# Mixer of an audio tower: scores and retention on 32x32 tiles of TensorE

**Profiler page.** One profiled execution on the slowest core, in us unless ns is written; L12 is line 12 of the kernel. 1 busy time (PEld: TensorE's weight loads), 2 busy tenths in 40 slices (PEclk: granted clock), 3 DMA queues, 4 the chain that ended last, 5 costly groups with the idle time before them and its releaser, 6 DMA issues.

```text
span 507.0 us, 10950 instructions
## 1 busy us (share of the span) xinstructions
PE 322.7 (64%) x2552; PEld 255.6 (50%) x2553; DVE 289.1 (57%) x1357; ACT 250.3 (49%) x718; POOL 254.0 (50%) x303
## 2 busy tenths in 40 slices
PE   0000168772786767675132089999999999993661
PEld 0000135451665456454132079999999999981110
DVE  0998897857267877865543613333333333332895
ACT  1370124341664557525322066777777767762563
POOL 3433432187316585585775615655556555551332
PEclk9999998886579797896655569999999999996877
DMA  6978790012000010010011212221212222116422
GB/s 249 342 287 337 270 334 22 17 32 53 1 1 22 21 42 12 33 43 12 32 42 43 85 42 58 57 58 55 58 57 55 62 57 57 53 38 202 154 59 83
DMA packets 35160, 44.81 MB, mean 88 GB/s; under 512 B 5631, under 2 KB 29356, under 8 KB 33086
## 3 DMA queue, kind: packets, MB, share of 16 engines
q1 hardware_dynamic: 28080, 33.39, 19.8%
q0 software_dynamic: 5344, 10.57, 6.5%
q10 hardware_dynamic: 1710, 0.57, 0.8%
HBM read 33.34 MB, written 11.62 MB: 89 GB/s over the span
## 4 chain that ended last, share of the span: by engine, by line
PE 40%; DVE 19%; POOL 15%; issue 10%; DMA 7%; DVEq 4%; ACT 4%; SPq 1%; ACTq 0%; POOLq 0%
PE pscore L1134 15%; PE bank L1122 13%; DVE xring L682 7%; POOL routed L395 5%; POOL hsel L387 5%; PE pscore L1132 2%; DVE prob L743 2%; POOL rstd L375 2%; DVE stats L710 2%; PE bank L977 2%; DMA xring<-x 2%; DMA routed<-xrow,pos 2%; PE bank L1114 2%; DMA hsel<-x,index 1%; PE pscore L1156 1%
## 5 line engine op out<-in xcount | busy, mean ns | idle before, releaser
L454 POOL DMA_INDIRECT pairs<-yslot,dest x71 | 77.1, 1085 | 39.4 <-issue 37.3
L590 ACT ACTIVATE hid<-bank,w_now 128x128 f32<-128x128 f32 x284 | 81.2, 368 | 28.8 <-PE bank L1122 28.8
L1134 PE MATMUL pscore<-w_s,hid 128*128 x568 | 82.7, 289 | 0.0
L1122 PE MATMUL bank<-xT,w_now 128*128 128x128 f32 x568 | 77.0, 279 | 0.0
L395 POOL DMA_INDIRECT routed<-xrow,pos x64 | 62.9, 982 | 22.5 <-issue 17.5
L1134 PEld LDWEIGHTS pscore<-w_s,hid 128*128 128x128 f32 x568 | 69.2, 192 | 4.8
L1122 PEld LDWEIGHTS bank<-xT,w_now 128*128 128x128 f32 x568 | 70.7, 196 | 0.3 <-ACT xT L582 0.2
L375 POOL TENSOR_TENSOR rstd<-var,halves 128x4 f32<-128x4 f32 (+1 forms) x24 | 29.7, 1237 | 70.3 <-DVEq L945 30.3
L682 DVE CUSTOM_DVE_ANT_0 xring<-xring,tokw 128x128 f32<-128x128 f32 x208 | 55.2, 330 | 11.7 <-DMA xring<-x 11.7
L909 DVE COPY w_now<-w_s 128x516 f32 x71 | 30.5, 429 | 45.3 <-issue 45.3
L923 DVE COPY yslot<-pscore 128x128 f32<-128x128 f32 x71 | 20.7, 292 | 52.3 <-PE pscore L1134 52.3
(11 more groups left out here) (176 smaller groups left out, 623.4 us busy)
## 6 DMA issues: line engine op xcount, KB each, us to landing
xring<-x SPq DMA_DIRECT2D x16, 1024.0 KB, 7.9
xin<-routed SPq DMA_DIRECT2D x71, 65.0 KB, 1.8
w_s<-L_ffn_W SPq DMA_DIRECT2D x16, 256.0 KB, 6.4
xring<-pairs SPq DMA_DIRECT2D x8, 512.0 KB, 7.5
out<-prob SPq DMA_DIRECT2D x8, 256.0 KB, 2.3
pairs<-yslot,dest POOLq DMA_INDIRECT x71, 2.4
routed<-xrow,pos POOLq DMA_INDIRECT x64, 2.3
cst<-consts SPq DMA_DIRECT2D x1, 712.0 KB, 12.8
```

The source lines that it names most:

```text
L454: nc.gpsimd.indirect_dma_start(out=pairs, out_offset=bass.IndirectOffsetOnAxis(ap=dest[:, u:u + 1], axis=0), in_=yslot[:, u, :], in_offset ...
L590: nc.scalar.activation(hid[:, u % 2, c, :], bank[2 + u % 2][:, c * P:(c + 1) * P], ACT.Gelu_apprx_tanh, bias=w1_now[:, u % 2, HID + c:HID ...
L1122: last = pe.matmul(bank[2 + u % 2][:, c * P:(c + 1) * P], w1_now[:, u % 2, c * P:(c + 1) * P], xT[:, u % 2, :], start=True, stop=True)
L1134: last = pe.matmul(dst, hid[:, u % 2, c, :], w2_s[:, ds(e, 1), c, :].rearrange("p a d -> p (a d)"), start=False, stop=(c == HC - 1))
```

**Timings so far.**

| what | value |
|---|---|
| time, median of 3 runs | 506.98 us (506.63 to 507.83) |
| profiled execution, its own time | 509.02 us |
| span of the profile | 507.0 us |
| granted TensorE clock, mean | 0.849 |
| TensorE matmul busy | 322.7 us (64%), 2552 instructions |
| VectorE busy | 289.1 us (57%), 1357 instructions |
| ScalarE busy | 250.3 us (49%) |
| GpSimd busy | 254.0 us (50%) |

**Reference program.**

```python
h = tok_ref(x, W, b)                                  # (128, 32, 128)
xn = layernorm(h)
# retention, 8 heads of 16, T = 32
scores = einsum('bhtd,bhsd->bhts', q, k) / sqrt(16)
out = einsum('bhts,bhsd->bhtd', scores * decay[None], v)   # decay is causal
normed = group_norm(out)                              # per token and head
h = h + silu(xn @ W_G + normed) @ W_O
h = h + ffn_ref(layernorm(h), ...)                    # router, top 2 of 8, W1, gelu, W2
```

**Change tried.** The scores are made for each sequence and pair of heads by itself: keys and queries of 32 tokens, one 32x32 tile of TensorE each, 64 matmuls a group in place of 16. All scores of a group fit in four banks, so VectorE multiplies them with the decay in one instruction a group, not four, and the decay constant shrinks to 32 columns a head. The retention contracts over 32 tokens for each sequence and head, 128 matmuls a group of 16 columns each in place of 32 of 128 columns, and writes with tokens in the partitions, straight to where the square and the norm read it. The copy of the retention result, its turn and the padded values are gone. `prob` and the values have two buffers. The hardware loop of the mixer is unrolled in all engines.

```diff
@@ mix_schedule
-            for i in range(-2, 3):
-                step(i)
-            with eng.Fori(3, G - 2) as i:
-                step(i)
-            for i in range(G - 2, G + 3):
+            for i in range(-2, G + 3):
                 step(i)
@@ ScalarE
-                if here(i - 1):
-                    act.wait_ge(s_ret, i)
-                    nc.scalar.activation(retT[:, :, :].rearrange("p a b -> p (a b)"), ps_ret[:, :], ACT.Copy).then_inc(s_retc, 1)
...
-                    for odd in range(2):
-                        nc.scalar.activation(vpad[:, :, odd, :].rearrange("p t (h e d) -> p t h e d", e=2, d=DH)[:, :, :, odd, :],
-                                             heads[:, :, :, odd, :], ACT.Copy).then_inc(s_vc, 1)
+                    nc.scalar.activation(values[:, i % 2, :, :].rearrange("p t d -> p (t d)"), ps_a[:, :], ACT.Copy).then_inc(s_vc, 1)
@@ VectorE
-            def probs(g, r):
-                dve.wait_ge(s_sc, g * 2 + r + 1)
-                for t in (2 * r, 2 * r + 1):
-                    nc.vector.tensor_tensor(prob[:, t, :, :].rearrange("p (j i) n -> p j (i n)", i=2), pscore[:, :, t % 2, :],
-                                            decay, ALU.mult).then_inc(s_prob, 1)
+            def probs(g):
+                dve.wait_ge(s_sc, g + 1)
+                nc.vector.tensor_tensor(prob[:, g % 2, :, :, :], pair_scores,
+                                        decay.unsqueeze(2).to_broadcast([P, 4, GT, 2 * T]), ALU.mult).then_inc(s_prob, 1)
@@ TensorE
-            def scores(g, r):
-                for t in (2 * r, 2 * r + 1):
-                    for j in range(4):
-                        last = pe.matmul(pscore[:, j, t % 2, :], kT[32 * j:32 * j + 32, t * P:(t + 1) * P],
-                                         qeo[32 * j:32 * j + 32, t, :, :].rearrange("p i n -> p (i n)"),
-                                         start=True, stop=True)
+            def scores(g):
+                for t in range(GT):
+                    for b in range(4):
+                        rows = slice(T * b, T * b + T)
+                        tokens = slice(t * P + T * b, t * P + T * b + T)
+                        for j in range(4):
+                            heads = slice(32 * j, 32 * j + 32)
+                            last = pe.matmul(pair_scores[rows, j, t, :], kT[heads, tokens], qeo[heads, t, :, rows],
+                                             start=True, stop=True)
                 last.then_inc(s_sc, 1)
-            def retention(g, r):
-                pe.wait_ge(s_prob, g * GT + 2 * r + 2)
-                for t in (2 * r, 2 * r + 1):
-                    for j in range(4):
-                        for odd in range(2):
-                            last = pe.matmul(ps_ret[32 * j:32 * j + 32, t * P:(t + 1) * P], vpad[:, t, odd, 32 * j:32 * j + 32],
-                                             prob[:, t, 2 * j + odd, :], start=(odd == 0), stop=(odd == 1))
-                if r == 1:
-                    last.then_inc(s_ret, 1)
+            def retention(g):
+                pe.wait_ge(s_prob, g + 1)
+                for t in range(GT):
+                    for h in range(HEADS):
+                        for b in range(4):
+                            rows = slice(T * b, T * b + T)
+                            last = pe.matmul(ps_a[rows, t * D + h * DH:t * D + (h + 1) * DH],
+                                             prob[rows, g % 2, h // 2, t, h % 2 * T:(h % 2 + 1) * T],
+                                             values[rows, g % 2, t, h * DH:(h + 1) * DH], start=True, stop=True)
+                last.then_inc(s_ret, 1)
@@ TensorE, step(i)
-                    scores(i, 0)
+                    scores(i)
...
                 if here(i - 1):
-                    pe.wait_ge(s_retc, i)
-                    if here(i):
-                        pe.wait_ge(s_vc, i * 2 + 2)
-                    turn(ps_a, retT, s_tret)
+                    pe.wait_ge(s_vc, min(i + 1, G))
+                    retention(i - 1)
```

More of the change, by code:

```diff
@@ L50 @@
 RING = 5
-C_MASK, C_ID = 0, HEADS * P
+C_MASK, C_ID = 0, HEADS * T
 C_PAR = C_ID + P
@@ L70, in constants @@
     s, t = p[:, None], p[None, :]
-    seen = (s // T == t // T) & (t >= s)
+    later = np.arange(T)[None, :] - (p % T)[:, None]
     for h in range(HEADS):
         gamma = 1.0 - 2.0 ** (-5.0 - h)
-        c[:, C_MASK + h * P:C_MASK + (h + 1) * P] = np.where(seen, gamma ** np.maximum(t - s, 0), 0.0)
+        c[:, C_MASK + h * T:C_MASK + (h + 1) * T] = np.where(later >= 0, gamma ** np.maximum(later, 0), 0.0)
     c[:, C_ID:C_ID + P] = np.eye(P)
@@ L114, in program @@
         cst = sb("cst", [P, C_ALL])
-        decay = cst[:, C_MASK:C_MASK + HEADS * P].rearrange("p (j n) -> p j n", j=4)
+        decay = cst[:, C_MASK:C_MASK + HEADS * T].rearrange("p (j n) -> p j n", j=4)
         ident = cst[:, C_ID:C_ID + P]
@@ L148, in program @@
         kT = sb("kT", [P, GN])
-        vpad = sb("vpad", [P, GT, 2, D])
-        retT = sb("retT", [P, GT, P])
-        prob = sb("prob", [P, GT, HEADS, P])
+        values = sb("values", [P, 2, GT, D])
+        prob = sb("prob", [P, 2, 4, GT, 2 * T])
         square = sb("square", [P, GN])
@@ L215, in program @@
         yfin = sb("yfin", [P, GT, D])
-        part1, part2 = [th, retT], [xhat, yfin]
+        part1, part2 = [th, ln], [xhat, yfin]
         y, yw = [act_s, pre], [normw, gate]
         nm4, minus4 = sb("nm4", [P, 2, GT]), sb("minus4", [P, 2, GT])
-        yo = prob[:, 0].rearrange("p (a t) d -> p a t d", a=2)
+        yo = prob[:, 0].rearrange("p (a t) h n -> p a t (h n)", a=2).rearrange("p a t (j d) -> p a (t j) d", d=D)
         stats3 = sb("stats3", [P, GT, 6])
@@ L223, in program @@
         pscore = ps("pscore", [P, 4, 2, 2 * P])
+        pair_scores = pscore[:, :, 0, :].rearrange("p j (t n) -> p j t n", t=GT)
         ps_ret, ps_a, ps_b, ps_c = bank
@@ L235, in program @@
         s_b1t, s_b1 = sem("s_b1t"), sem("s_b1")
-        s_scoreA, s_prod, s_zero = sem("s_scoreA"), sem("s_prod"), sem("s_zero")
+        s_scoreA, s_prod = sem("s_scoreA"), sem("s_prod")
         s_stat1, s_rs1, s_nm1, s_ln = sem("s_stat1"), sem("s_rs1"), sem("s_nm1"), sem("s_ln")
@@ L240, in program @@
         s_qc, s_kc, s_vc, s_gc = (sem(n) for n in ("s_qc", "s_kc", "s_vc", "s_gc"))
-        s_sc, s_prob, s_ret, s_retc, s_tret = (sem(n) for n in ("s_sc", "s_prob", "s_ret", "s_retc", "s_tret"))
+        s_sc, s_prob, s_ret = (sem(n) for n in ("s_sc", "s_prob", "s_ret"))
         s_sq, s_gvar = sem("s_sq"), sem("s_gvar")
@@ L369, in _ @@
         def _(pool):
-            nc.gpsimd.memset(vpad[:, :, :, :], 0.0).then_inc(s_zero, 1)
             nc.gpsimd.memset(halves[:, :], -0.5).then_inc(s_half, 1)
@@ L517, in step @@
                     act.wait_ge(s_g, i + 1)
-                    heads = ps_a[:, :].rearrange("p (t h e d) -> p t h e d", t=GT, e=2, d=DH)
-                    if isinstance(i, int) and i == 0:
-                        act.wait_ge(s_zero, 1)
-                    for odd in range(2):
-                        nc.scalar.activation(vpad[:, :, odd, :].rearrange("p t (h e d) -> p t h e d", e=2, d=DH)[:, :, :, odd, :],
-                                             heads[:, :, :, odd, :], ACT.Copy).then_inc(s_vc, 1)
+                    nc.scalar.activation(values[:, i % 2, :, :].rearrange("p t d -> p (t d)"), ps_a[:, :], ACT.Copy).then_inc(s_vc, 1)
                     nc.scalar.activation(hn2[:, ds(i * GT, GT), :].rearrange("p a b -> p (a b)"), ps_b[:, :], ACT.Copy).then_inc(s_gc, 1)
@@ L528, in step @@
                 if here(i - 1):
-                    act.wait_ge(s_tret, i)
+                    act.wait_ge(s_ret, i)
                     if here(i - 2):
@@ L761, in step @@
                 if here(i):
-                    probs(i, 0)
+                    probs(i)
                 if here(i - 2):
@@ L819, in step @@
                     head_variances(i)
-                if here(i):
-                    probs(i, 1)
                 if here(i - 3):
@@ L1002, in step @@
                     if here(i - 1):
-                        pe.wait_ge(s_prob, i * GT)
-                    scores(i, 0)
+                        pe.wait_ge(s_prob, i)
+                    scores(i)
                 if here(i - 3):
@@ L1009, in step @@
                     turn(ps_b, xhat, s_t3)
-                if here(i - 1):
-                    retention(i - 1, 1)
                 if here(i):
@@ L1069, in step @@
                               start=False, stop=True).then_inc(s_rank, 1)
-                if here(i):
-                    pe.wait_ge(s_prob, i * GT + 2)
-                    scores(i, 1)
                 if isinstance(i, int) and i == 1:
@@ L1082, in step @@
                     pe.matmul(ps_c[:, :], wq_s[:, :], lnT[:, :], start=True, stop=True).then_inc(s_q, 1)
[L1083 to L1089, removed]
             pe.wait_ge(s_cst, 16)
```

**After the run.** Slower: a run takes 3.0% more time than it did.

The changed kernel takes 522.89 us (median of 4 runs, 520.66 to 525.1) against 507.4 us before: 3.0% slower, ratio 1.0301 (95% interval 1.0249 to 1.0354). The profiled execution took 520.66 us with a span of 518.8 us.

A forecast was written before the change was run, and what follows sets the result against it. TensorE's in-order chain was to set the step, 22.1 us against 20.5: +8 us over five steady steps, +3 for the last retention, -4 for the first steps, -2 for loop branches, so +5 us: 512 us, 80% range 496 to 528.

The forecast's parts named there:

- the forecast rise of 5 us: Whole kernel: +8 us steady steps, +3 us last retention steps, -4 us first two steps, -2 us missing loop branches.
- a small record costs 25 to 35 ns, so that TensorE gets 3 to 7 us more a group: TensorE's scores and retention: 128 and 256 records a group, 9.6 to 13.4 us added against 6.5 us removed.
- The bounds: Nearest measured TensorE records: retention 35 ns, scores 72 ns, small bf16 products about 25 ns, an estimate.
- with records of 20 ns or less the kernel ends near 495 us: Rival: independent 32x32 tiles overlap, TensorE's step is under 19 us, VectorE's saving counts every step; chance of faster 0.36.
- VectorE's saving: Mixer: three of four decay products removed, each 1.22 us on VectorE, 3.6 us a group; counts every step in the rival.
- all of it is one in-order chain, with TensorE's step at 22.1 us against 20.5: Middle mixer steps: other products, unavoidable waits, scores and retention in one TensorE chain, 11 + 11.1 us at 29 ns.
- the other products at 9.5 us a step: TensorE's products in a step besides scores and retention, estimated at about 9.5 us, plus about 1.5 us of waits.
- The edges: First two steps give back about 4 us, last retention's steps add about 3 us, missing loop branches give about 2 us.

The follow-up runs named there:

- The narrow kernel: Kernel before, each score product streaming 64 columns in place of 256, each retention product 32 in place of 128: 509.68 us against 508.61, ratio 1.0025.

**Why the prediction was right, and where it was not.**

Forecast were 512 us in 496 to 528, slower with 0.57; measured 522.89 us. The side was right and the range held; the forecast rise of 5 us was a third of the measured one, and several terms were wrong in opposite directions, so that the range held in part by luck.

**The main cause.** The retention of the changed kernel, 128 small products a group in 5.4 us from its first to its last (3.5 of work, a gap of 1.29, 0.62 of work), stands in one in-order row of TensorE between the product of the head norm and the output product, and that row is in the loop that sets each step. Only a turn of 0.63 us stood there before, whereas the old retention was in two halves at the start and the end of the step. This costs 5.3 us a step (1.72 to 7.02 us from the copy of the values to the output product); VectorE gives back 2.2 us (10.16 to 7.99 us), and the step goes from 20.5 to 23.9 us. With a quarter of the retention alone, all else as changed, the kernel took 497.5 us in place of 522.9. With spare products put into TensorE's waits it took 520.8 us, and with four more a group inside retention 534.9 and 530.7 us: 9.9 to 14.1 us more for products worth about 13.8 (32 of 0.43 us each, an estimate from the 0.87 us that two in a row took at a granted clock of 1.00). So it is shown that time in retention counts in full or nearly so. About half of its price there, or somewhat more, is the granted clock of 0.50 and a gap, and not the products themselves. The changed kernel took 8.28 us from the start of retention to the add behind the output product, where the kernel before took 2.20 us from the turn (161.10 to 163.30): 6.08 us more. One group of the kernel with spare products inside retention had a clock of 1.00 and no gap, and took 7.05 us with four spare products in it, 1.7 to 2.5 us (0.43 or 0.63 us each). That leaves 4.5 to 5.3 us, an estimate from one group: 2.3 to 3.1 of the 6.08 us for retention on the chain, and 3.8 to 2.9 us for the clock of 0.50 and the gap.

**That a small record costs 25 to 35 ns, so that TensorE gets 3 to 7 us more a group: wrong.** (A float32 product stands in the profile as two records: 1024 products of retention as x2048.) A record cost 14.3 ns of busy time in retention and 13.3 ns in scores, 5.4 us a group together, 1.1 us less than leaves. All of that saving is in the scores; retention takes 29.3 us over the eight groups where retention and its turn took 29.0. The bounds came from rows of products with 128 and 256 columns or from full-array bf16 ones, and none of them has small tiles in all rows and columns of the array. (For the bf16 ones I also took off a latency of 0.17 us; one of them, 8 columns wide, lasts 0.166 us in the trace of the kernel before, L1066.) The two records of one float32 product of retention are 28.6 ns together, with their weight loads alongside.

**That with records of 20 ns or less the kernel ends near 495 us: wrong, and it is the more useful miss.** The condition held and the kernel was 3% slower. I had priced TensorE by busy time, and not asked where in the step the new work stands. Nor had VectorE's saving the worth that I gave it there: with retention cut to a quarter GpSimd's scatters held the middle steps at 20.1 to 20.3 us, where the kernel before had 19.5 to 20.4.

**That all of it is one in-order chain, with TensorE's step at 22.1 us against 20.5: right in kind.** The middle steps took 23.0 to 23.7 us, and their chain of waits does run through TensorE. I reached 22.1 with small products twice too dear and full ones too cheap, and the two errors partly cancelled.

**Not foreseen: the clock.** I took the other products at 9.5 us a step, about what they take at a granted clock of 1.00: their rows there add up to 9.3 us (4.82 from 196.87 to 202.57 in the kernel with the waits filled, 4.45 from 161.59 to 166.24 in the kernel before). In the changed kernel they ran mostly at 0.50 (0.64 in the mean of a middle step, 0.83 before): value product 2.08 us where 1.05 had been measured at 1.00, output product 1.92 us where 1.09 had been. The kernel before with a quarter of the columns in scores and retention, the same instructions otherwise, had 0.67. The clock is the reason why TensorE's busy time rose although its list of work shrank. Of the 3.5 us that a step grew, it took at least 1.15 us on the chain: the turn and the output product behind retention last 2.86 us to the add at a granted clock of 0.50, and lasted 1.71 us at 1.00. Together with the gap it took 2.9 to 3.8 us of the way from retention to the add, the estimate above; its share of that through retention is open. The narrow kernel took only 1.1 us more (ratio 1.0025), but its output products in the middle steps ran at a clock of 1.00 (1.06 us). With the changed kernel's waits filled by spare products the clock was 0.86 in the step from 189.04 to 212.51, the value product 1.05 us, and the kernel still took 520.8 us, as TensorE then waited 1.57 us for ScalarE; but behind retention the output products still took 1.91 us or more in every group. So a clock of 1.00 ahead of retention brought about 2 us, and no run had it through retention and behind it in every middle step.

**Not foreseen: a gap for instructions.** In seven of eight groups retention stops once for 1.1 to 2.0 us with no releaser, and the scores do once for 1.7 us. The queue of instruction loads carries 30 packets in place of 9, and one of 16 KB runs from 181.12 to 182.38 us, just ahead of the gap from 182.48 to 183.78. At all eight gaps TensorE goes on 1.3 to 1.5 us after such a packet has landed. That the gap is the wait for that load is argued from these times; no run took it away alone.

**The edges: near.** The first steps gave back 2.3 us (forecast 4), the steps behind the middle cost 2.6 us (forecast 3), and unrolling alone gave 2.6 us (forecast 2; ratio 0.9957, interval 0.992 to 0.9994).

**Open** is how the cost of retention on the chain divides between the products, the gap and the clock when each is taken away alone in every group, and whether a retention in two halves, as before, would keep VectorE's gain. With retention at the head of TensorE's row in place of its end the kernel took 525.3 us: it stays on the chain, because the head norm frees its PSUM bank only there.

**What to carry to other kernels.**

Ask of work that becomes cheaper in sum whether it also stays where it was: here TensorE's part fell by 1.1 us a group, but retention moved from two places at the edges of the step to one place on the loop that sets it, where the turn it replaced had taken 0.6 us. Before counting on another engine's saving, look for the next bound: with most of retention gone GpSimd's scatters still held the middle steps at 20.1 to 20.3 us where the kernel before had 19.5 to 20.4, so there was nothing to win in them. Narrow products need not save busy time: with a quarter of the columns TensorE's did not fall at all (15.0 us a step against 15.1), as the granted clock was 0.67 in place of 0.83. And ask of an experiment on the clock where in the step it changes the clock: spare products in the waits raised it to 1.00 ahead of retention, and behind retention it was 0.50 as before.

**What the hardware showed.**

- 32x32 tiles with 16 or 64 streamed float32 columns cost 14.3 and 13.3 ns of busy time per record in the mean, weight loads of 32 columns alongside; the retention products before them, 128 rows by 32 columns of the array with 128 streamed columns, came every 35 ns (1.12 us for 32, at a granted clock of 1.00). The price goes with the clock: 128 records of scores took 1.47 us at 144.02 us, where the granted clock was 1.00, and 1.96 us at 100.46 us, where it was 0.50.
- At equal busy time the granted clock was lower with fewer columns: the same instructions with a quarter of the columns in scores and retention had 0.67 where the full ones had 0.83 (15.0 and 15.1 us busy), and with retention and scores as small tiles it was 0.64 at 18.8 us busy of 23.7.
- A dense run of small products met gaps of 1.1 to 2.0 us with no releaser, in seven of eight groups of retention, each ending 1.3 to 1.5 us after a 16 KB packet of the instruction queue had landed; straight-line code without such runs, the kernel before unrolled, was no slower (506.0 us against 508.6).
